# A four-bit staircase on all partitions: level maps with zero rows, summed by the full identity

**Profiler page.** The page is one execution under the profiler, slowest core; times in us unless marked ns, Lnnn a source line. Parts: engine busy times, 40 slices in busy tenths (PEclk is TensorE's granted clock), DMA queues, the critical chain, the costliest instruction groups (busy, mean ns, idle before and its releaser), DMA issues. The chain is left out here.

```text
span 2197.7 us, 29279 instructions
## 1 busy us (share of the span) xinstructions
PE 1843.4 (84%) x9904; PEld 1282.7 (58%) x9920; DVE 1213.8 (55%) x2717; ACT 747.1 (34%) x1761; POOL 66.0 (3%) x81
## 2 busy tenths in 40 slices
PE   1788789999668988989599999999979935999992
PEld 1333334456437877877286766666634334999991
DVE  6677744456566666766776666666634221333332
ACT  1255511444312434444253444334422211322220
POOL 0000000000000000000000000000000032000005
PEclk7899955999867999999799999999989956999996
DMA  5000000000414211211400000000061031111103
GB/s 149 29 1 1 1 0 16 8 1 1 141 32 156 58 47 37 61 38 29 131 1 1 1 1 0 0 0 1 1 219 49 1 118 53 33 33 33 36 29 120
DMA packets 65378, 91.66 MB, mean 42 GB/s; under 512 B 4866, under 2 KB 44424, under 8 KB 65015
## 3 DMA queue, kind: packets, MB, share of 16 engines
q1 hardware_dynamic: 61682, 81.83, 12.4%
q0 software_dynamic: 3072, 8.39, 1.2%
q10 hardware_dynamic: 532, 0.25, 0.1%
HBM read 73.44 MB, written 17.02 MB: 41 GB/s over the span
## 5 line engine op out<-in xcount | busy, mean ns | idle before, releaser
L1125 PE MATMUL bank<-tail_parts 128*128 128x512 f32 x2592 | 622.4, 398 | 49.0 <-DVE tail_parts L1532 17.3
L1125 PEld LDWEIGHTS bank<-tail_parts 128*128 128x128 f32 x2592 | 487.0, 191 | 164.3 <-issue 46.9
L1116 ACT ACTIVATE tail_parts<-arena 128x512 fp32r<-128x512 f32 (+1 forms) x241 | 125.4, 554 | 177.5 <-DVE arena L1547 138.8
L2394 ACT ACTIVATE arena<-bank,arena 128x128 f32<-128x128 f32 x312 | 89.3, 369 | 210.7 <-PE bank L2368 108.0
L2368 PE MATMUL bank<-arena,tail_experts 128*128 128x128 f32 x1248 | 146.8, 276 | 0.0
L2368 PEld LDWEIGHTS bank<-arena,tail_experts 128*128 128x128 f32 x1248 | 143.7, 193 | 0.1
L1749 PE MATMUL bank<-arena 128*128 128x512 f32 x256 | 126.9, 622 | 8.6 <-DVE arena L1894 8.6
L1823 ACT ACTIVATE arena<-bank 32x128 f32<-32x128 f32 x256 | 68.8, 269 | 163.8 <-PE bank L1775 159.0
L396 PE MATMUL bank<-arena 128*64 128x384 f32 x512 | 98.0, 503 | 29.4 <-ACT arena L401 29.4
L1809 ACT ACTIVATE arena<-bank,arena 128x512 f32<-128x512 f32 x128 | 87.9, 689 | 59.0 <-PE bank L1125 54.1
L2418 DVE COPY tail_experts<-arena 128x2048 f32 x39 | 47.9, 1227 | 108.6 <-PE bank L2368 108.6
(11 more groups left out here) (316 smaller groups left out, 2552.7 us busy)
## 6 DMA issues: line engine op xcount, KB each, us to landing
arena<-router_weights SPq DMA_DIRECT2D x32, 512.0 KB, 4.9
arena<-in_L_ffn_W_dram SPq DMA_DIRECT2D x16, 512.0 KB, 11.2
arena<-in_L_ffn_W_dram SPq DMA_DIRECT2D x8, 1024.0 KB
arena<-in_L_cond_qkv_w_dram SPq DMA_DIRECT2D x1, 6144.0 KB, 23.1
slot_inputs<-arena SPq DMA_DIRECT2D x2, 2496.0 KB, 18.1
arena<-slot_inputs SPq DMA_DIRECT2D x39, 128.0 KB, 2.0
slot_outputs<-arena SPq DMA_DIRECT2D x39, 128.0 KB, 1.7
arena<-in_x_dram SPq DMA_DIRECT2D x2, 1024.0 KB, 11.3
```

The source lines that it names most:

```text
L1116: return nc.scalar.activation(high, x, ACT.Copy) if by_act else nc.vector.tensor_copy(high, x)
L1125: last = nc.tensor.matmul(to, w(a, k), x(b, k), start=start and k == 0 and i == 0, stop=stop and k == chunks - 1 and i == 2)
L2394: nc.scalar.activation(to[:, a, :], of[:, a * P:(a + 1) * P], ACT.Gelu, bias=m.biasB[:, bass.ds(e * HC + (at + a), 1)]).then_inc(out, 1)
```

**Old kernel.**

| what | before |
|---|---|
| time, median of 3 runs (lowest to highest) | 2194.19 us (2193.82 to 2200.81) |
| time of the profiled execution | 2199.55 us |
| its span in the profile | 2197.7 us |
| TensorE busy, products | 1843.4 us (84%) |
| VectorE busy | 1213.8 us (55%) |
| ScalarE busy | 747.1 us (34%) |
| mean granted TensorE clock, whole span | 0.902 |
| products of the staircase (line 783) | 180, first start 298.6 us, last start 375.0 us |
| level maps (line 792) | 45, 88 x 2048 bf16 |

**Task.**

```python
def nf4_quantize(w):
    ...
    scalers_1 = jnp.max(jnp.abs(blocks), axis=1)
    ...
    scaled = (blocks / scalers_1[:, None]).reshape(-1)
    idx = jnp.argmin(jnp.abs(scaled[:, None] - NF4), axis=-1).astype(jnp.uint8)
    ...
w1 = nf4_roundtrip(weight1)   # (704, 256), bf16
w2 = nf4_roundtrip(weight2)   # (704, 256)
w3 = nf4_roundtrip(weight3)   # (256, 704)
a = jnp.einsum('bsd,fd->bsf', x, w1)
b = jnp.einsum('bsd,fd->bsf', x, w2)
h = jax.nn.silu(a) * b
return jnp.einsum('bsf,df->bsd', h, w3)
```

**Patch.** The buffers of the scaled values and of the level maps reach over all 128 partitions. Partitions 64 to 127 of the three scaled buffers are set to zero at the program's start, before the scales are worked out (88 of 128 partitions hold data, and rows 64 to 87 are then overwritten with it). The maps are made for all 128 partitions, and the products take all 128 rows and the full 128 x 128 identity and write all 128 partitions of the banks. What reads the banks still reads 88 partitions.

```diff
--- before.py
+++ after.py
@@ -163,6 +163,7 @@
     ld_x, ld_cond, ld_bias, ld_w = sem("ld_x"), sem("ld_cond"), sem("ld_bias"), sem("ld_w0")
     ld_gru0, m.ld_w2 = sem("ld_gru0"), sem("ld_w2")
     m.ld_gru0 = ld_gru0
+    rest_zero = m.nf4.rest_zero = sem("nf4_rest_zeroed")
     const_ready, ident_zero, ident_done = sem("const_ready"), sem("ident_zero"), sem("ident_done")
     xt_done, xt_copied, absd = sem("x_transposed"), sem("xT_copied"), sem("absum_done")
     tot, scl, rcp, rnd, qd = sem("absum_total"), sem("wscale_done"), sem("wscale_recip"), sem("w_rounded"), sem("w_ternary")
@@ -284,6 +285,8 @@
 
         @block.vector
         def _(dve):
+            for v in m.nf4.all_scaled:
+                nc.vector.memset(v[NSB // 32 * 32:P], 0.0).then_inc(rest_zero, 1)
             dve.wait_ge(ident_done, 1)
             nc.vector.tensor_scalar(b_mask[:, 0:1], m.ident[0:3, 0:1], 1.0, None, ALU.subtract).then_inc(gb, 1)
             nc.vector.tensor_scalar(b_mask[:, 1:2], m.ident[0:3, 2:3], -1.0, None, ALU.mult).then_inc(gb, 1)
@@ -683,11 +686,10 @@
     c = carver(m.arena, WL2)
     n = m.nf4 = Names()
     n.w = [c(SUPER, BLOCK, dtype=BF16, parts=NSB) for _ in range(3)]
-    n.scaled = [c(SUPER, BLOCK, dtype=BF16, parts=NSB) for _ in range(3)]
+    n.all_scaled = [c(SUPER, BLOCK, dtype=BF16) for _ in range(3)]
+    n.scaled = [v[0:NSB] for v in n.all_scaled]
     n.level_at = c.place[0]
-    n.level = [c(SUPER, BLOCK, dtype=BF16, parts=NSB) for _ in range(2)]
-    n.pos = c(SUPER, BLOCK, dtype=BF16, parts=NSB)
-    n.neg = c(SUPER, BLOCK, dtype=BF16, parts=NSB)
+    n.level = [c(SUPER, BLOCK, dtype=BF16) for _ in range(4)]
     n.level_end = c.place[0]
     n.scale = [c(SUPER, dtype=BF16, parts=NSB) for _ in range(3)]
     n.stat = [[c(SUPER, parts=NSB) for _ in range(6)] for _ in range(3)]
@@ -725,6 +727,7 @@
     def scales(dve):
         v = nc.vector
         dve.wait_ge(n.ld, 48)
+        dve.wait_ge(n.rest_zero, 3)
         for j in range(3):
             mx, ce, q, rq, t, rmx = n.stat[j]
             v.tensor_reduce(mx, n.w[j], AX.X, ALU.max, apply_absolute_value=True).then_inc(s.max, 1)
@@ -769,7 +772,7 @@
     values, least = nf4_steps()
     steps = len(values) - 1
     lvl, added, valued = (sem(k) for k in ("nf4_level", "nf4_added", "nf4_valued"))
-    level = n.level + [n.pos, n.neg]
+    level = n.level
     flat = lambda v: v.rearrange("p a b -> p (a b)")
     CUT = TILE // BLOCK
     cuts = SUPER // CUT
@@ -780,7 +783,7 @@
             for i in range(steps):
                 pe.wait_ge(lvl, c * steps + i + 1)
                 for q in range(cuts):
-                    last = nc.tensor.matmul(bank[c % 2 * cuts + q][0:NSB, :], m.ident16[0:NSB, 0:NSB],
+                    last = nc.tensor.matmul(bank[c % 2 * cuts + q][:, :], m.ident16,
                                             flat(level[(c * steps + i) % 4])[:, q * TILE:(q + 1) * TILE], start=i == 0, stop=i == steps - 1)
                 last.then_inc(added, 1)
 
@@ -789,7 +792,7 @@
         for i in range(steps):
             at = c * steps + i
             wait(dve, added, at - 3)
-            v.tensor_scalar(level[at % 4], n.scaled[js[c]], least[i + 1], values[i + 1] - values[i], ALU.is_ge,
+            v.tensor_scalar(level[at % 4], n.all_scaled[js[c]], least[i + 1], values[i + 1] - values[i], ALU.is_ge,
                             ALU.mult).then_inc(lvl, 1)
 
     def value(dve, c):
```

**Estimate beforehand.** TensorE was taken to bound the staircase, at 1.2 GHz. From 2194.2 us, 35.5 us for the faster stage and 1.5 us for the next layer's warm start come off: 2157 us, between 2151 and 2169.

**After the run.** New time over old: 0.9831, so faster.

| what | before | after |
|---|---|---|
| median (lowest to highest), 4 runs each | 2195.32 us (2193.82 to 2200.81) | 2158.81 us (2155.45 to 2162.14) |
| ratio, 95% interval | | 0.9831, 0.9809 to 0.9853 |
| span of the profiled execution | 2197.7 us | 2154.9 us |
| TensorE busy, products | 1843.4 us | 1800.3 us |
| VectorE busy | 1213.8 us | 1216.0 us |

The kernel is 36.5 us faster by the medians (a fourth run of the kernel before has moved its median from 2194.19 to 2195.32 us). The lines of the change moved down by three: the products are now line 786, the maps line 795, the values line 804.

What follows compares the result with a forecast made beforehand.

Steps and rivals of the forecast that it cites:

- some 4 us: Staircase: the granted TensorE clock was to rise to 2.4 GHz this long into the stage.
- The size of the stage: Staircase's 180 products: 41.5 us instead of 77.0, so 35.5 us less.
- 2 us for the slow beginning: Start of the staircase: about 2 us added to the products' 38.5 us.
- a wait at the third matrix: Staircase: the third matrix waits for a bank, adding 1 us.
- TensorE stays the limit: Staircase at 2.4 GHz: a four-product step of 0.86 us still exceeds VectorE's 0.69 us map; more rows cost neither engine time.
- A warm start for the next layer: Next layer's first products: start at the high clock and give back about 1.5 us.
- The first matrix's round trip through memory: Staircase's first matrix: the trip starts after its values (2.47 us) and should just be hidden.
- Zeroing in VectorE's idle time: Program start: the zeroing falls into VectorE's wait for loads; no time was added to the sum.
- 88 of 128 rows and columns: Staircase operands: their partial size, not idleness, sets the stage apart at clock 0.50; the change removes just that.
- The rival in the prediction: Staircase: the identity's zeros keep 1.2 GHz and zeroing delays the scales about 3 us; 2197 us; no separate chance given.

**Why the prediction was right, and where its reasoning was not.**

**The main cause.** The change makes the staircase's products read all 128 rows of TensorE, and with that the granted clock goes from 1.2 to 2.4 GHz about 4.5 us into the stage (forecast: some 4 us), where before it had stayed at 0.50 through 77.0 us of unbroken products. With the 128 rows alone (columns cut back to 88) the kernel took 2158.15 us, as fast as the full change at 2158.81; with the 128 columns alone it took 2196.41 us, a ratio to before of 0.9994 (0.9978 to 1.001). The same products as before the change, put back into the changed kernel with its wider maps and its zeroing, took 2195.4 us, a ratio of 0.9987 (0.9971 to 1.0002). So the clock is all of the gain that these runs can resolve.

**The size of the stage.** Forecast: 180 products 214 ns apart, 2 us for the slow beginning and 1 us for a wait at the third matrix, 41.5 us in all. Measured from the first product to the end of the last: 41.8 us, with 41.4 us busy and one break of 0.41 us. The forecast had the third matrix wait for a bank; what ended the break is its first map, which VectorE makes after the first matrix's values. Two maps start 0.86 us apart, so four products take that long: 0.216 us each. The Trainium skill's page "TensorE: Matmul & The Clock Gate", section "Wait — 56ns, not 53.3ns?", gives 426.7 ns for 512 columns at the low clock and 215.7 ns at the high one; the trace agrees with both (77.0 / 180 = 428 ns before, 216 ns after). From the stage's first product to the next layer's first weight load it was 84.28 us and is 48.77: the forecast 35.5 us less.

**TensorE stays the limit, maps cost next to nothing more.** Right: a map takes 693 ns on 128 partitions and 689 on 88, still less than the 863 ns of four products, and at the high clock VectorE waits 0.17 us before most maps.

**A warm start for the next layer, 1.5 us.** This step failed: the layer does not start warm. Between the last transposes (end at 344.0 us) and the layer's first product (347.61 us) TensorE is idle for 3.6 us, as it was for 3.9 us before the change, and the clock falls to 0.50 at about 344.3 us. The layer's first eight products of 384 columns take 2.83 us as before. The following eight take 1.63 us instead of 2.04, and from the layer's first weight load to its first turn of the state it is 354.78 - 347.58 = 7.20 us instead of 390.31 - 382.87 = 7.44 us, 0.24 us less; but this comes with the moment at which the clock rises in the layer (3.5 us after its first product here, 4.3 before), which differs between kernels without regard to the staircase. With a fast staircase and the products' columns cut back to 88 the same eight took 2.77 us, with the 40 added products of 128 rows 2.43 and 2.27 us; with a slow staircase (columns alone, or only the maps widened) 2.44 and 2.09 us. The forecast of 2157 us lies 1.8 us below the measured 2158.81; this term is of that size, but so is the noise of the medians.

**The first matrix's round trip through memory.** Forecast: just hidden. It is hidden with room: its second transfer is issued at 329.99 us and lands 2.9 us later, its transposes start at 340.46 us, and TensorE does not wait for it.

**Zeroing in VectorE's idle time.** Right: three fills of 0.91 us each fall into the first 4.2 us, and the staircase's first product starts at 298.81 us instead of 298.59.

**What the prediction gave as the reason.** It said that 88 of 128 rows and columns set the staircase apart, that idleness wasn't it, and that removing just that would raise the clock. The outcome is as forecast, but the step was too broad in two ways. Columns play no part. And "88 rows hold the clock down" is not what happens: with 40 products of 128 rows put ahead of the unchanged 88-row staircase, the clock rose in the added ones and stayed at 1.00 through all 180 products, which then took 39.2 us instead of 77.0; the kernel took 2165.44 us (2163.66 to 2168.35). With 40 added products of 88 rows and columns it stayed at 0.50 and the kernel took 2215.86 us (one execution). So 88 rows keep the clock from rising, not from staying up. Other heights were not tried. The rival in the prediction, that the identity's zeros hold the clock down, falls too: the changed kernel multiplies by the full identity at 1.00.

**More in the profiles than in the medians.** The two profiled executions differ by 42.8 us, the medians by 36.5. The first 35.4 us are there by 578 us into the run, and the attention's first product (line 1738 before, 1741 after) starts 36.0 us earlier (1114.6 and 1078.6 us). Between it and the router of the last layer (first starts 1759.9 and 1717.9 us, 42.0 us) 6 us more appear, in code that the change doesn't touch. Over 484 us of that stretch the granted clock is 0.97 before and 0.99 after. But the change did not bring these 6 us: from the attention's first product to the router's it is 645.3 us in this one execution of the kernel before, and 639.2 to 639.4 us in the profiles of all seven other runs, among them those whose staircase stayed at the low clock. That dips of the clock make up the 6 us is not shown, but executions do differ that way: of 19 runs of the kernel before, the six up to 2194.51 us had a mean granted clock of 0.903 or 0.904, the five from 2201.5 us on one of 0.898 to 0.900.

**What to carry to other kernels.**

Look at the granted clock stage by stage, not at its mean: 0.902 over the span hid a stage of 77 us at 0.50 in which TensorE was never idle. Where such a stage uses only part of the rows, try the operands at all 128 rows. Here it cost the products nothing and a map next to nothing (689 to 693 ns), the added rows had to be set to defined values first (three fills of 0.91 us), and padding the columns was not needed. Only 88 rows were compared with 128; from which height on the clock rises is open. Where the rows can't be widened, full-height products ahead of a stage that runs without breaks may do: 40 of them, 10.7 us long, made the kernel 28.8 us faster here. Fewer were not tried.

**What was not expected of the hardware.**

- An unbroken stream of 88-row products does not get the high clock in 77 us, and not with 17.3 us of further 88-row products ahead; the same stream keeps it for 39.2 us once 128-row products have raised it. What let the clock rise here was thus not what it took to keep it up. The Trainium skill's page "TensorE: Matmul & The Clock Gate", section "What's actually happening", says that "the default state is throttled, and activity releases the throttle". The trace agrees for 128 rows (clock up 4.5 us after the first product), but for 88 rows the measurement decides: being busy all the time did not release it.
- Zero weights in the added rows don't keep the clock from rising: with 128 rows and 88 columns the added rows of the stationary identity hold only zeros, and the clock rose as with the full identity (0.56 in the window from 301 to 302 us, 1.00 in the next).
- The high clock was lost again in the 3.6 us in which TensorE was idle between the staircase's transposes and the next layer, whose first eight products took 2.83 us at the low clock after as before.
